# Ones-matmuls in TensorE's pauses of the first and last groups, and first weights in three transfers

**Profiler page.** The page is one execution under the profiler, slowest core; times in us unless marked ns, Lnnn a source line. Parts: engine busy times, 40 slices in busy tenths (PEclk is TensorE's granted clock), DMA queues, the critical chain, the costliest instruction groups (busy, mean ns, idle before and its releaser), DMA issues.

```text
span 1045.6 us, 18911 instructions
## 1 busy us (share of the span) xinstructions
PE 971.0 (93%) x6760; PEld 742.4 (71%) x6760; DVE 717.1 (69%) x1275; ACT 752.8 (72%) x2031; POOL 483.1 (46%) x391
## 2 busy tenths in 40 slices
PE   5879989999999999999999999999999999979554
PEld 3666757777787777777787777777787777767333
DVE  1345767777686867677686867678686867776662
ACT  4465677877888787877888787877888787864521
POOL 1105444635446354635446354635446354643440
PEclk9798999999999999999999999999999999989776
DMA  7104224060604224060704225060604225050500
GB/s 278 38 0 75 45 49 71 25 104 1 121 9 85 44 58 72 18 112 1 120 9 85 45 57 72 13 117 1 120 10 84 46 57 73 23 81 3 82 18 10
DMA packets 37116, 60.91 MB, mean 58 GB/s; under 512 B 10464, under 2 KB 13088, under 8 KB 36896
## 3 DMA queue, kind: packets, MB, share of 16 engines
q1 hardware_dynamic: 37024, 59.72, 31.4%
...
HBM read 21.95 MB, written 4.19 MB: 25 GB/s over the span
## 4 chain that ended last, share of the span: by engine, by line
PE 86%; DVE 6%; ACT 3%; issue 2%; POOL 2%; DMA 1%; POOLq 0%; SPq 0%; DVEq 0%; ACTq 0%
PE psum L375 38%; PE psum L476 11%; PE psum L393 6%; PE psum L438 5%; PE psum L400 4%; PE psum L424 3%; PE psum L380 3%; PE psum L546 3%; PE psum L450 3%; DVE tmp L898 2%; PE psum L506 2%; PE psum L556 2%; PE psum L494 2%; POOL xm L972 1%; PE psum L552 1%
## 5 line engine op out<-in xcount | busy, mean ns | idle before, releaser
L989 POOL TENSOR_TENSOR rs<-st,rr 128x512 f32<-128x512 f32 x128 | 188.3, 1481 | 265.1 <-DVE st L920 253.0
L964 POOL TENSOR_TENSOR probs<-probs,rsum 128x512 f32<-128x512 f32 x128 | 146.0, 1141 | 205.6 <-DVE rsum L809 204.2
L621 ACT ACTIVATE probs<-psum,neg_max 128x128 f32<-128x128 f32 x512 | 180.7, 398 | 19.7 <-DVE neg_max L804 19.4
L593 ACT ACT_TABLE_LOAD x126 | 161.7, 1283 | 2.3
L920 DVE TENSOR_TENSOR_SCAN st<-decay,kv 128x512 f32<-128x512 f32 x128 | 156.2, 1232 | 0.2
L375 PE MATMUL psum<-xm,w_sb 128*128 128x256 f32 x512 | 125.1, 393 | 1.6 <-POOL xm L972 1.0
L621 ACT ACTIVATION_READ_ACCUMULATOR probs<-psum,neg_max 128x1 f32 x512 | 121.6, 238 | 0.0
L375 PEld LDWEIGHTS psum<-xm,w_sb 128*128 128x128 f32 x512 | 96.7, 194 | 31.8 <-issue 15.9
L375 PE MATMUL psum<-y,w_sb 128*128 128x256 f32 x512 | 117.2, 388 | 2.2 <-DVE y L837 2.2
L476 PE MATMUL psum<-hid,w_sb 128*128 128x256 f32 x512 | 113.1, 379 | 0.0
L375 PEld LDWEIGHTS psum<-y,w_sb 128*128 128x128 f32 x512 | 97.7, 193 | 19.0 <-issue 3.0
...
## 6 DMA issues: line engine op xcount, KB each, us to landing
vb<-vr SPq DMA_DIRECT2D x128, 256.0 KB, 7.4
...
```

Source lines behind the costliest of these rows:

```text
L593: sc.preload_act_table_set(table)
L621: last = fn(probs[:, u % PROBS, n, :], bank(g, f"s{u}")[:, n * P:(n + 1) * P], ACT.Exp, bias=neg_max[:, u % PROBS, n:n + 1], accum_out=sum ...
L964: tt(probs[:, u % PROBS, :, :], probs[:, u % PROBS, :, :], rsum[:, u % PROBS, :].unsqueeze(2).broadcast_to([P, 4, KEYS]), ALU.mult).then_i ...
L989: tt(rs[:, (RH * g + n) % RS, :], st[:, n % 2, :], flat(rr), ALU.mult).then_inc(rs_made.sem, 1)
```

**Starting point.**

- median of 3 runs: 1046.31 us (1045.92 to 1046.83)
- profiled execution, its own time: 1047.43 us
- its span, first to last instruction: 1045.6 us
- mean granted TensorE clock: 0.961
- PE, DVE, ACT, POOL busy: 971.0, 717.1, 752.8, 483.1 us

**Computes.**

```
# layer 0: latents x attend to [ctx, x]
q = x @ q_w + q_b;  k, v = split([ctx, x] @ kv_w + kv_b)
p = softmax(where(mask, q k^T / 16, -inf))
a = (p v) @ out_w + out_b + x
x = gelu(rmsnorm(a) @ w1 + b1) @ w2 + b2 + x

# layer 1: state rows come from ctx
xa = layernorm(x);  sx = shifted(xa) - xa
xxx = tanh((xa + sx * maa_x) @ maa_w1) -> five mixes, each @ maa_w2
xk, xw, xv, xr, xg = xa + sx * (maa_stack + mix)
w = exp(-exp(td + tanh(xw @ td_w1) @ td_w2));  r, k, v = xr Wr, xk Wk, xv Wv
g = silu(xg Wg)
s = scan over positions: out_t = r_t (u k_t v_t + s);  s = k_t v_t + w_t s
x1 = x + groupnorm(out) * g @ Wo
xc = layernorm(x1);  mix to xk2, xr2
out = x1 + sigmoid(xr2 Wfr) * (relu(xk2 Wfk)^2 Wfv)
```

**Modification.** Three things. First, a table `WARM` names pieces of groups 0, 1, 2, 13, 14 and 15; ahead of each of them PE runs so many matmuls of `ones_bf` by `ones_bf` (128 x 128 by 128 x 512, bf16), 224 in all, into the bank that the piece is about to fill, and the piece overwrites them. Second, the weights of q, k and v come in three transfers of 256 KB, in the order q, `h`, k, `vec`, v. Third, ACT loads its first table ahead of everything, the one that `ex` needs, so that the second load goes. The order strings are now written out for the first and last turns as well (`PE_FIRST`, `PE_LAST` and so on, not shown); the orders of DVE and POOL come out as they were, and those of PE, ACT and SP differ only by what is said here. `GROUP_BANK` is empty.

```diff
-W_PARTS = (("q", "v"), ("o", "w1"), ("maa1", "Wg"), ("Wfk", "Wfv"))
+W_PARTS = (("q", "q"), ("o", "w1"), ("maa1", "Wg"), ("Wfk", "Wfv"), ("k", "k"), ("v", "v"))
...
-SP_ORDER = """3:spread 0:h 4:store 0:mask 0:load0 1:s0 1:xa 0:row0 3:row1 0:load1"""
+SP_ORDER = """3:spread 0:h 0:loadk 0:loadv 4:store 0:mask 0:load0 1:s0 1:xa 0:row0 3:row1 0:load1"""
...
+WARM = {(0, "k0"): 17, (0, "va0"): 5, (0, "tr5"): 2, (0, "tr6"): 3, (0, "mean0"): 6, (0, "var0"): 8, (1, "tr1"): 9, (0, "maa"): 4, (0, "xp"): 2, (1,
+        "var0"): 5, (2, "tr1"): 2, (1, "maa"): 4, (13, "var1"): 2, (15, "rms"): 10, (15, "w0"): 6, (15, "mean0"): 2, (15, "V"): 3, (14, "var1"): 11,
+        (15, "ga0"): 71, (15, "gvar"): 3, (15, "O"): 17, (15, "mean1"): 5, (15, "var1"): 8, (15, "fk"): 19}
...
+                elif piece == "loadk":
+                    load_weights(4)
+                    sp.dma_start(vec[:, :], VEC[:, :]).then_inc(ld_vec.sem, 16)
+                elif piece == "loadv":
+                    load_weights(5)
...
-            sp.dma_start(vec[:, :], VEC[:, :]).then_inc(ld_vec.sem, 16)
             load_weights(0)
...
+            def multiply_ones(n, to):
+
+                for _ in range(n):
+                    mm(to, ones_bf[:, :], ones_bf[:, :].unsqueeze(1).broadcast_to([P, 4, P]), start=True, stop=True)
+
             def piece_of(g, piece):
+                if (g, piece) in WARM:
+                    pe.wait_ge(fills.sem, 1)
+                    multiply_ones(WARM[g, piece], opened(g, OPENS[piece][0]))
                 if piece in ("q", "k0", "k1", "v0", "v1"):
                     if g == 0:
-                        pe.wait_ge(ld_w[0].sem, 16)
+                        pe.wait_ge(ld_w[{"q": 0, "k": 4, "v": 5}[piece[0]]].sem, 16)
                     wait(pe, h_in, g, 16)
...
             fn = nc.scalar.activation
-            loaded = [None]
+            loaded = [LEARNT]
+            sc.preload_act_table_set(LEARNT)
```

More of the change, by code:

```diff
@@ L65 @@
         "red": 6, "cen": 6, "gvar": 4, "O": 7, "mean1": 4, "var1": 1, "fk": 4, "fr": 5, "fv": 0}
+GROUP_BANK = {
+}
+FIRST_TURNS, LAST_TURN = 4, 15
+PE_FIRST = """0:k0 0:q 0:k1 0:v0 0:sc0 0:tr0 0:tr1 0:v1 0:tr3 0:sc1 0:tr2 0:va0 0:tr5 0:tr6 0:tr4 0:tr7 0:bias 0:va1 1:k0 0:o 1:q 1:k1 0:rms 1:v0 1:sc0 0:w0 0:w1
+0:w2 0:w3 0:c0 0:c1 0:c2 0:c3 0:mean0 0:var0 1:tr0 1:tr1 0:maa 0:xp 1:v1 1:tr3 0:td1 0:x4 1:sc1 0:V 0:K 1:tr2 0:R 1:va0 1:tr5 1:tr6 1:tr4 1:tr7 0:td2
+1:va1 2:k0 1:o 2:q 2:k1 1:rms 2:v0 2:sc0 1:w0 1:w1 1:w2 1:w3 1:c0 1:c1 1:c2 1:c3 0:ga0 0:G 1:mean0 0:coef 1:var0 0:ga1 2:tr0 2:tr1 1:maa 0:cen 1:xp
@@ L66 @@
+0:gvar 2:v1 2:tr3 1:td1 1:x4 2:sc1 1:V 1:K 2:tr2 0:O 1:R 2:va0 2:tr5 2:tr6 2:tr4 2:tr7 0:mean1 1:td2 2:va1 3:k0 0:var1 2:o 3:q 3:k1 2:rms 3:v0 3:sc0
+2:w0 2:w1 2:w2 2:w3 2:c0 2:c1 2:c2 2:c3 1:ga0 1:G 2:mean0"""
 PE_ORDER = """3:coef 4:fk 2:var0 4:fr 3:ga1 4:fv 1:tr0 1:tr1 2:maa 3:cen 2:xp 3:gvar 1:v1 1:tr3 2:td1 2:x4 1:sc1 2:V 2:K 1:tr2 3:O 2:R 1:va0 1:tr5 1:tr6 1:tr4 1:tr7
 3:mean1 2:td2 1:bias 1:va1 0:k0 3:var1 1:o 0:q 0:k1 1:rms 0:v0 0:sc0 1:w0 1:w1 1:w2 1:w3 1:c0 1:c1 1:c2 1:c3 2:ga0 2:G 1:mean0"""
-ACT_ORDER = """1:ex7 2:K 2:R 1:pt5 1:ev0 3:row1 1:pt7 2:e1 3:sq1 1:ev1 2:decay 3:lnr1 1:ysq 0:qt 0:kt1 0:kt0 1:lna 0:vv0 3:sh1 0:ex0 0:ex1 1:ge0 1:ge1
@@ L69 @@
-1:ge2 1:ge3 0:ex2 0:ex3 2:G 1:sq0 1:lnr0 3:relu 1:sh0 3:tr 1:first 1:th 0:pt1 2:gsq 2:lng 0:row0
-1:tw 0:vv1 2:gu 0:ex4 1:V 0:pt3 0:ex5 0:ex6"""
+PE_LAST = """12:coef 11:fk 13:var0 11:fr 12:ga1 11:fv 14:tr0 14:tr1 13:maa 12:cen 13:xp 12:gvar 14:v1 14:tr3 13:td1 13:x4 14:sc1 13:V 13:K 14:tr2 12:O 13:R 14:va0
+14:tr5 14:tr6 14:tr4 14:tr7 12:mean1 13:td2 14:va1 15:k0 12:var1 14:o 15:q 15:k1 14:rms 15:v0 15:sc0 14:w0 14:w1 14:w2 14:w3 14:c0 14:c1 14:c2 14:c3
+13:ga0 13:G 14:mean0 13:coef 12:fk 14:var0 12:fr 13:ga1 12:fv 15:tr0 15:tr1 14:maa 13:cen 14:xp 13:gvar 15:v1 15:tr3 14:td1 14:x4 15:sc1 14:V 14:K
@@ new lines @@
+15:tr2 13:O 14:R 15:va0 15:tr5 15:tr6 15:tr4 15:tr7 13:mean1 14:td2 15:va1 13:var1 15:o 15:rms 15:w0 15:w1 15:w2 15:w3 15:c0 15:c1 15:c2 15:c3 14:ga0
+14:G 15:mean0 14:coef 13:fk 15:var0 13:fr 14:ga1 13:fv 15:maa 14:cen 15:xp 14:gvar 15:td1 15:x4 15:V 15:K 14:O 15:R 14:mean1 15:td2 14:var1 15:ga0
+15:G 15:coef 14:fk 14:fr 15:ga1 14:fv 15:cen 15:gvar 15:O 15:mean1 15:var1 15:fk 15:fr 15:fv"""
+ACT_FIRST = """0:qt 0:kt1 0:kt0 0:vv0 0:ex0 0:ex1 0:ex2 0:ex3 0:pt1 0:row0 0:vv1 0:ex4 0:pt3 0:ex5 0:ex6 0:ex7 0:pt5 0:ev0 0:pt7 0:ev1 0:ysq 1:qt 1:kt1 1:kt0 0:lna
@@ new lines @@
+1:gsq 1:lng 3:row0 2:tw 3:vv1 1:gu 3:ex4 2:V 3:pt3 3:ex5 3:ex6"""
+ACT_ORDER = """1:ex7 2:K 2:R 1:pt5 1:ev0 3:row1 1:pt7 2:e1 3:sq1 1:ev1 2:decay 3:lnr1 1:ysq 0:qt 0:kt1 0:kt0 1:lna 0:vv0 3:sh1 0:ex0 0:ex1 1:ge0 1:ge1 1:ge2 1:ge3
+0:ex2 0:ex3 2:G 1:sq0 1:lnr0 3:relu 1:sh0 3:tr 1:first 1:th 0:pt1 2:gsq 2:lng 0:row0 1:tw 0:vv1 2:gu 0:ex4 1:V 0:pt3 0:ex5 0:ex6"""
+ACT_LAST = """14:ex7 13:K 13:R 14:pt5 14:ev0 12:row1 14:pt7 13:e1 12:sq1 14:ev1 13:decay 12:lnr1 14:ysq 15:qt 15:kt1 15:kt0 14:lna 15:vv0 12:sh1 15:ex0 15:ex1
@@ new lines @@
+14:ge0 14:ge1 14:ge2 14:ge3 15:ex2 15:ex3 13:G 14:sq0 14:lnr0 12:relu 14:sh0 12:tr 14:first 14:th 15:pt1 13:gsq 13:lng 15:row0 14:tw 15:vv1 13:gu
+15:ex4 14:V 15:pt3 15:ex5 15:ex6 15:ex7 14:K 14:R 15:pt5 15:ev0 13:row1 15:pt7 14:e1 13:sq1 15:ev1 14:decay 13:lnr1 15:ysq 15:lna 13:sh1 15:ge0 15:ge1
+15:ge2 15:ge3 14:G 15:sq0 15:lnr0 13:relu 15:sh0 13:tr 15:first 15:th 14:gsq 14:lng 15:tw 14:gu 15:V 15:K 15:R 14:row1 15:e1 14:sq1 15:decay 14:lnr1
+14:sh1 15:G 14:relu 14:tr 15:gsq 15:lng 15:gu 15:row1 15:sq1 15:lnr1 15:sh1 15:relu 15:tr"""
@@ L71 @@
+2:in2 2:pt0 0:sum 2:in3 1:tm0 1:tm1 1:tm2 0:gn 1:tm3 2:mx4 1:tm4 0:og 2:mx5 2:in4 2:mx6 2:pt2 2:mx7 2:in5 0:res 2:in6 3:mask 2:in7 0:hm1 2:pt6 2:pt4
+2:at0 0:ct1 0:hv1 2:at1 1:kv0 1:kv1 1:st0 2:y"""
 DVE_ORDER = """2:ysum 4:nm1 3:kv2 3:st1 2:yn 3:st2 1:mx0 1:mx1 3:kv3 4:sx1 3:kv4 4:xf0 4:xf1 3:st3 3:st4 3:kv5 1:mx2 1:mx3 3:st5 3:kv6 2:fold1 3:kv7 1:in0 2:fold2
@@ new lines @@
+14:in0 12:st6 13:x1 13:hm0 13:ct0 12:st7 13:hv0 12:gate 12:bonus 13:nm0 14:in1 13:sx0 13:z 14:in2 14:pt0 12:sum 14:in3 11:fin 13:tm0 13:tm1 13:tm2
+12:gn 13:tm3 14:mx4 13:tm4 12:og 14:mx5 14:in4 14:mx6 14:pt2 14:mx7 14:in5 12:res 14:in6 15:mask 14:in7 12:hm1 14:pt6 14:pt4 14:at0 12:ct1 12:hv1
+14:at1 13:kv0 13:kv1 13:st0 14:y 14:ysum 12:nm1 13:kv2 13:st1 14:yn 13:st2 15:mx0 15:mx1 13:kv3 12:sx1 13:kv4 12:xf0 12:xf1 13:st3 13:st4 13:kv5
+15:mx2 15:mx3 13:st5 13:kv6 13:kv7 15:in0 13:st6 14:x1 14:hm0 14:ct0 13:st7 14:hv0 13:gate 13:bonus 14:nm0 15:in1 14:sx0 14:z 15:in2 15:pt0 13:sum
@@ L79 @@
+ONCE = ("bias", "loadk", "loadv", "load0", "load1", "fold0", "fold1", "fold2")
 OPENS = {"bias": ["bias"], "q": ["q"], "k0": ["k0"], "k1": ["k1"], "v0": ["v0"], "v1": ["v1"], "sc0": ["s0", "s1", "s2", "s3"], "sc1": ["s4", "s5", "s6", "s7"],
@@ L85, with tokens, turns @@
 WIDE = ("td2", "x4")
[L88 to L92, removed]
+def tokens(order):
+    return [(int(p.split(":")[0]), p.split(":")[1]) for p in order.split()]
+def turns(first, order, last):
+    pieces = tokens(order)
+    steady = [(i - lag, piece) for i in range(FIRST_TURNS, LAST_TURN) for lag, piece in pieces
+              if 0 <= i - lag < GROUPS and (piece not in ONCE or i == lag)]
+    return tokens(first) + steady + tokens(last)
 def tenants():
     use, before, counts, last = {}, {}, [0] * 8, [None] * 8
-    for g, piece in turns(PE_ORDER):
+    for g, piece in turns(PE_FIRST, PE_ORDER, PE_LAST):
         for name in OPENS.get(piece, ()):
-            bank = BANK[name]
+            bank = GROUP_BANK.get(g, {}).get(name, BANK[name])
             use[g, name] = (bank, counts[bank])
```

37 lines of the change are left out of this document (30 added, 7 removed).

**Outcome.** Faster: a run takes 1.8% less time than it did.

The kernel after takes 1026.91 us (median of 4 runs, 1026.45 to 1030.25), the kernel before beside it 1046.57 (4 runs). The ratio is 0.9819, 95% interval 0.9803 to 0.9835: 19.7 us faster. The prediction said 1028.0 and 1023 to 1036.

The account below looks back on a forecast made before the run. PE was taken as the bound, busy 971.0 of 1045.6 us, with idle time and lower-clock matmuls near both ends. Terms A to G summed to 18.4 us saved, giving a forecast of 1028 us, range 1023 to 1036.

Parts of the forecast that it names:

- A: Kernel start: earlier data, ones ahead of k0 and the early table load save 4.9 us.
- B: Second half of group 0's attention: five ones ahead of va0 keep the upper clock level, saving 3.5 us.
- C: Group 0's normalisation, z to first tmp and the variance matmul ahead, at the upper level: 2.4 us saved.
- D: Group 1's normalisation, from z to the first tmp, at the upper level: 1.6 us saved.
- E: Last group's MLP: first 32 passes at the upper level, less two ones ahead of mean0; 2.0 us saved.
- K and V: Last group's K and V, 16 passes: taken as 0, bound -1.6 us, as the pause ahead of the decay matmuls stays empty.
- F: Long pause ahead of ga0 in the last group: only 0.4 us saved, since ga1 needs POOL's last product.
- G: Tail: O, var1, fk and fr on one path at the upper level, 3.6 us saved.
- rival 3: Ones-matmuls cost 0.43 us each and overrun their pauses, making the kernel slower at 1065 us; 5%.
- Rival 1: The clock falls despite the ones in group 0's second attention half, whose gain is lost: 1031.4 us; 25%.
- rival 2: More holds than counted: K and V (-1.6) and group 0 from 23 to 29.4 us (-2.8), giving 1024 us; 12%.
- Rival 4: DVE and POOL set more of the ends: C, D and E halve, A at its lower bound; 1032.5 us; 10%.

Follow-up runs that it names:

- second trace: The kernel after run once more, unchanged, and traced again; 1026.86 us, ratio 0.9811 to the kernel before.
- half run: The kernel after with the ones in each pause halved, 126 in all, the 17 ahead of k0 kept; 1030.15 us, ratio 0.9854.

**Why the prediction was right, and where it was not.**

The leads between the traces, term by term; each is the difference of a row's start before and after, less what came ahead of it. The last column sets the second trace of the kernel after against the same trace of before.

| term | predicted | measured | second trace |
|---|---|---|---|
| A start | -4.9 | -4.60 | -4.93 |
| 23 to 29.4 us (sc to tr) | 0 | -1.35 | +0.08 |
| B second half of group 0 (tr to o) | -3.5 | -2.94 | -3.46 |
| C group 0's normalisation | -2.4 | -2.96 | -2.96 |
| D group 1's | -1.6 | -1.65 | -1.66 |
| E last group's MLP | -2.0 | -2.00 | -1.99 |
| K and V | 0 | -1.55 | -1.56 |
| F long pause | -0.4 | -0.40 | -0.40 |
| G tail | -3.6 | -3.44 | -3.44 |
| between the rows | | -0.1 | 0.0 |
| sum | -18.4 | -21.0 | -20.3 |

**The price of a ones-matmul** was right: 0.218 us in the long pause, 30.81 us for 142 in the run with doubled counts. With it rival 3 is out: all 224 ones didn't come out slower than none. What it warned of, ones that overrun and make the kernel slower, shows in that run.

**A** was right in its parts. k0 begins at 6.84 (6.7 taken), set by the ones and not by the data; in other traces the data decides, up to 7.21 us. k1, behind q, begins 3.32 us earlier (3.65 taken, where 13.85 less 10.15 would be 3.70), and the table load gives its 1.28.

**The stretch from 23 us, and B**, are where the first trace agrees in part by luck: B fell 0.56 us short and the stretch ahead of it gave 1.35 that nobody had counted. I took it that ones ahead of `va0` keep the level, and that the banks' readers are done before the pauses. The second is wrong: the reader of `va0`'s bank was an activation, and the ones began only at 27.82. In the first trace the level was lost right behind them, which I had named as a sign of being wrong, and what B gained there came from its early return, as in the run without ones, whose tr to o took 13.27. The first holds in the other seven traces with these ones: clock 1.00 from tr to o, and in the second trace both terms come out as predicted. What the ones of B are worth is thus 0.6 us (12.70 against 13.27) to 3.5 (against 16.16), by when the level would have returned without them. The stretch from sc to tr, which I left empty, takes 10.90 us with ones in it and the level kept, in two of two traces, and 11.4 to 13.3 in all others. Rival 1's fall came in one trace, and its price was wrong: B was not lost. The transposes, on which it put the fall, hold the level in the run that has them in place of the ones.

**C** was 0.6 us better: the pattern that I took from the last group, 3.91 us from z to tmp, contains a two-pass product of 1.1 us that group 0 has not got; after, z at 70.68 to tmp at 74.15 is 3.47. **D**, **E** and **G** came as worked out. But for D one run shows that the 1.6 us are the price of a fall at that moment, which needn't come. **F** came to its number, and `ga1` waits for POOL, whose last product ends at 992.75; but the 0.4 us also come with the pause empty, so the ones are not shown to have brought them. The 71 ones did overrun their pause: 15.3 us, by the prediction's own price, are more than 14.87, and `ga0` came 0.39 us later than before, which its slack took up.

**K and V** are rival 2's first half: taken as 0 because the largest pause ahead of them stays empty. The level held, and in the trace without the three ones it held as well, so there it wasn't they that kept it. What did is open: from xf to O(14) all ten traces with ones take 18.9 to 19.1 us and the two without 20.5, and the half run is among the ten although it had lost the level at the MLP (8.64 us for the 32 passes).

This and C's 0.6 are about the 2 us by which the second trace beats the sum. Rival 4 is out: no term came at half its size.
